# Hybrid model, two mixture-of-experts layers: expert results written to their tokens' rows inside the expert stage

## The chip, the cores and the metric

The kernel runs on one core of one Trainium2 chip, as one launch. The metric is device time in microseconds of that core. The timed runs shown for a kernel differ by some tenths of a per cent. The profile is of one further execution, taken by the hardware profiler.

## The reference, cut to what matters

Input `x` is 4 batches of 1024 tokens of 128 channels. Two attention layers with feed-forward and mixing parts come first. After them one layer is applied twice (`m0` and `m1` in the kernel, a single-head attention between them); only its end matters here: 16 experts, two per token, and at most `cap` tokens in each.

```python
# E, TOP_K, FFN = 16, 2, 256; CAP_FACTOR = 1.25; T = 4096 tokens, H_ = 128
logits = ln2 @ router_weight.T
...                                # the two largest of 16, softmax weights `gate`
cap = int(np.ceil(T * TOP_K / E * CAP_FACTOR))        # 640
...                                # pos: running number of the entry in its expert
keep = pos < cap
pos_c = jnp.where(keep, pos, cap)
buf = jnp.zeros((E, cap + 1, H_), dtype)
buf = buf.at[exp_idx, pos_c].add(ln2[tok] * keep[:, None].astype(dtype))
h1 = jax.nn.gelu(jnp.einsum('ech,efh->ecf', buf, moe_w1))
h2 = jnp.einsum('ecf,ehf->ech', h1, moe_w2)
out_ent = h2[exp_idx, pos_c] * (gate * keep.astype(dtype))[:, None]
moe_out = jnp.zeros((T, H_), dtype).at[tok].add(out_ent)
```

So every token row goes to two experts' buffers, and its two results come back, each times its gate, and are added.

## The kernel before, in words

The program is a row of blocks, one after another. A block holds one instruction list for each engine; no engine begins the next block before all engines have ended their list, so a block lasts as long as its slowest list, issue of DMAs included. Order inside a block is by semaphores written out by hand: `wait_ge(s, n)` holds the engine's whole queue until the counter `s` has reached n. Many counters are raised by hand at the start (`sem_inc`), so that the first rounds pass. 128 tokens are a tile (one token per partition); there are 32 tiles, and 8 chunks of 4 tiles. `xs` holds the running sum of all layers, `[128, 32, 128]`, in SBUF.

- **Start** (`constants`, `load_x`, `zero_buffers`, lines 63 to 120): POOL makes masks, SP loads `x`, then POOL clears a tile, and SP writes it in nine transfers of 576 KB over the experts' buffer `buf` and in one over the last 128 rows of `h2`. The layernorm of the first layer is the next block.
- **Routing** (`route`, from line 1688): VectorE finds the two experts of each token, its place in them, the gate and the row number `slot`, in a chain of small operations.
- **Dispatch** (`dispatch`, line 1800): POOL scatters `z` (the normalised tokens) into `buf`, 64 indirect DMAs of 128 rows of 512 B. The rows of `buf` are 16 experts x 640 slots, and spare rows behind them for tokens that found no place.
- **Experts** (`experts`, line 1872): 16 rounds, everything in two buffers. SP loads an expert's 640 rows `xe` (`rows`, line 1910) as soon as the buffer's last content has been transposed, and its two weights. TensorE transposes the five tiles (`turn`), ScalarE copies them with gain and bias to `xT`, TensorE multiplies (`first_products`), ScalarE applies Gelu, TensorE multiplies again (`last_products`). VectorE copies the result from PSUM to `ye` (line 2016) when POOL has freed the buffer (`s_free`). POOL stores `ye` to `h2` in one transfer (line 2026), waits for the store of the expert before and raises `s_free`. The order on TensorE, line 1998 on, is: first products of expert 2i+1, transposes of 2i+2, last products of 2i, first products of 2i+2, transposes of 2i+3, last products of 2i+1.
- **Combining** (`Combination`, line 1817): POOL gathers the two result rows of every token from `h2`, 64 indirect DMAs of 128 rows (line 1832), into a ring of 16 tiles. VectorE adds each, times its gate, to `xs` (line 1843). In `m0` this lies inside the next layernorm (`arriving`), chunk by chunk; in `m1` the chunks are stored as the output by SP (line 1868), and the program ends.

Of the kernel before, what the change touches and what calls it, by code (L numbers as in the profile page):

```python
# [13 lines left out]
U32 = mybir.dt.uint32  # L14
# [76 lines left out]
def zero_buffers(nc, k, scr):  # L91

    with ExitStack() as st:
        zeros = k.zeros
        made = Ctx(nc, st, "zero").sem("made")
        block = st.enter_context(nc.Block())

        @block.gpsimd
        def _(pool):
            pool.memset(zeros[:], 0.0).then_inc(made, 1)  # L100

        @block.sync
# [20 lines left out]
def layernorm(nc, k, tag, src, zdst=None, hT=None, gain=None, bias=None, add_to=None, arriving=None):  # L123
# [6 lines left out]
    with ExitStack() as st:  # L130
# [141 lines left out]
        @block.gpsimd  # L272
        def _(pool):
            if arriving:
                arriving.fetch(pool)
            if both:
                pool.sem_inc(s_cp, 2)
                with pool.Fori(0, NC // 2) as i:
                    for g in range(2):
                        ch = 2 * i + g  # L280
                        pool.wait_ge(s_zv, 2 * ch + 2)
                        pool.wait_ge(s_za, 2 * ch + 6)
                        pool.sem_inc(s_passed, 1)
                        pool.tensor_copy(zdst[:, ds(8 * i + 4 * g, 4), :], ring[:, g, :, :]).then_inc(s_cp, 1)
# [1174 lines left out]
RING = 16  # L1459


class GpsimdDmaSems:
# [3 lines left out]
    def __init__(self, c):  # L1466
        self.uses = 0
        self.scattered = c.sem("scattered")
        self.gathered = [c.sem(f"gathered{i}") for i in range(RING)]
        self.rows_stored = [c.sem(f"rows_stored{i}") for i in range(2)]  # L1470


def attention_and_experts(nc, k, tag, ins, scr, xs, finish):


    p = lambda n: ins["L1_ffn_" + n]
    with ExitStack() as outer:
        co = Ctx(nc, outer, tag)
        zt = co.sb("zt", [P, NT, P])
        hT = co.sb("hT", [P, N])  # L1480
        layernorm(nc, k, tag + "a", xs, zdst=zt)
        layernorm(nc, k, tag + "b", zt, hT=linear_view(hT), gain=p("ln1_weight"), bias=p("ln1_bias"))
# [8 lines left out]
        z = co.sb("z", [P, NT, P])  # L1491
        layernorm(nc, k, tag + "c", zt, zdst=z, hT=linear_view(hT), gain=p("ln2_weight"), bias=p("ln2_bias"), add_to=xs)
        gate = co.sb("gate", [P, 2, NT])
        slot = co.sb("slot", [P, 4, NT], U32)
        route(nc, k, tag + "r", hT, gate, slot)
        dispatch(nc, k, tag + "d", z, slot, scr.buf)
        experts(nc, k, tag + "e", p("ln2_weight"), p("ln2_bias"), scr.buf, scr.h2)
        with ExitStack() as st:
            finish(Combination(k, Ctx(nc, st, tag + "f"), gate, slot, scr.h2, xs))
        k.gp.uses += 1  # L1500
# [187 lines left out]
def route(nc, k, tag, hT, gate, slot):  # L1688


    with ExitStack() as outer:
# [3 lines left out]
        with ExitStack() as st:  # L1695
# [20 lines left out]
            @block.gpsimd  # L1716
            def _(pool):
                pool.iota(iota[:], pattern=[[1, NE]], base=0, channel_multiplier=0,
                          allow_small_or_imprecise_dtypes=True).then_inc(s_io, 1)
                pool.wait_ge(s_io, 1)  # L1720
                pool.iota(spare[:], pattern=[[P, 2 * NT]], base=SLOTS, channel_multiplier=1,
                          allow_small_or_imprecise_dtypes=True).then_inc(s_io, 1)

            @block.vector
            def _(dve):
# [14 lines left out]
                dve.wait_ge(s_io, 2)  # L1740
# [4 lines left out]
                assert steps[0] == 2 * NT + 4  # L1745
# [9 lines left out]
                assert steps[0] == 2 * NT + 9  # L1755
# [15 lines left out]
                step(dve.tensor_copy(slot[:, 0:2], rowf[:]))  # L1771
                step(dve.tensor_scalar(rowf[:], rowf[:], float(SLOTS), None, ALU.min))
                step(dve.tensor_copy(slot[:, 2:4], rowf[:]))

            @block.scalar
            def _(act):
                for ch in range(NC):
                    act.wait_ge(s_t, ch + 1)
                    act.activation(selT[:, ch * CH:(ch + 1) * CH], turned[:, ch % 4, :], ACT.Copy).then_inc(s_c, 1)
                act.wait_ge(s_dve, 2 * NT + 5)  # L1780
                act.activation(logits[:], logits[:], ACT.Exp).then_inc(s_exp, 1)

            @block.tensor
            def _(pe):

                pe.wait_ge(s_dve, 2 * NT + 4)
# [7 lines left out]
                pe.wait_ge(s_dve, 2 * NT + 9)  # L1794
# [5 lines left out]
def dispatch(nc, k, tag, z, slot, buf):  # L1800

    with ExitStack() as st:  # L1802
# [4 lines left out]
        def _(pool):  # L1807

            pool.wait_ge(k.zeroed, 16 * 10)
# [7 lines left out]
class Combination:  # L1817
# [3 lines left out]
    def __init__(self, k, c, gate, slot, h2, xs):  # L1821
        self.gate, self.slot, self.h2, self.xs = gate, slot, h2, xs
        self.rows = c.sb("rows", [P, RING, P])
        self.gathered, self.before = k.gp.gathered, 16 * (2 * NT // RING) * k.gp.uses
        self.added = c.sem("added")

    def fetch(self, pool):
        for u in range(2 * NT):
            if u >= RING:

                pool.wait_ge(self.added, u - RING + 1)
            pool.indirect_dma_start(self.rows[:, u % RING, :], None, self.h2, bass.IndirectOffsetOnAxis(  # L1832
                ap=self.slot[:, 2 + u % 2, u // 2:u // 2 + 1], axis=0)).then_inc(self.gathered[u % RING], 16)

    def add(self, dve, ch):

        for u in range(8 * ch, 8 * ch + 8):
            n, t = u % 2, u // 2
            dve.wait_ge(self.gathered[u % RING], self.before + 16 * (u // RING + 1))  # L1839
            if n:  # L1840

                dve.wait_ge(self.added, u)  # L1842
            dve.scalar_tensor_tensor(self.xs[:, t, :], self.rows[:, u % RING, :], self.gate[:, n, t:t + 1],  # L1843
                                     self.xs[:, t, :], ALU.mult, ALU.add).then_inc(self.added, 1)
        dve.wait_ge(self.added, 8 * ch + 8)


def combine_and_store(nc, combination, out):

    with ExitStack() as st:  # L1850
# [3 lines left out]
        @block.gpsimd  # L1854
        def _(pool):
            combination.fetch(pool)
# [15 lines left out]
def experts(nc, k, tag, gain, bias, buf, h2):  # L1872
# [3 lines left out]
    with ExitStack() as st:  # L1876
# [4 lines left out]
        xe = c.sb("xe", [P, 2, CT, P])  # L1881
# [8 lines left out]
        s_o, before = k.gp.rows_stored, 16 * (NE // 2) * k.gp.uses  # L1890
# [12 lines left out]
        def _(sp):  # L1903
# [58 lines left out]
        def _(pe):  # L1962
            def turn(e, g, pair):
# [3 lines left out]
                for t in range(CT):  # L1967
                    last = pe.transpose(turned[:, t * P:(t + 1) * P], xe[:, g, t, :], k.ident[:])
# [42 lines left out]
        def _(dve):  # L2011
            def step(e, g, _more):
                dve.wait_ge(s_y, e + 3)

                dve.wait_ge(s_free, e + 1)
                dve.tensor_copy(ye[:, g, :, :], y[:, 0:CAP].rearrange("p (t n) -> p t n", n=P)).then_inc(s_ye, 1)  # L2016

            over_experts(dve, step)

        @block.gpsimd  # L2020
        def _(pool):
            pool.sem_inc(s_free, 2)
            for e in range(NE):

                pool.wait_ge(s_ye, e + 2)
                pool.dma_start(h2[e * CAP:(e + 1) * CAP, :].rearrange("(t p) n -> p t n", p=P),
                               ye[:, e % 2, :, :]).then_inc(s_o[e % 2], 16)
                if e > 0:
                    pool.wait_ge(s_o[(e - 1) % 2], before + 16 * ((e - 1) // 2 + 1))
                    pool.sem_inc(s_free, 1)  # L2030
            pool.wait_ge(s_o[(NE - 1) % 2], before + 16 * (NE // 2))
# [207 lines left out]
class Scratch:  # L2239


    def __init__(self, nc):
# [8 lines left out]
        self.buf, self.h2 = d("buf", (SLOTS + 2 * N, P)), d("h2", (SLOTS + P, P))  # L2251
# [3 lines left out]
def program(nc, ins, out):  # L2255
# [3 lines left out]
    with ExitStack() as st:  # L2259
# [7 lines left out]
        k.zeroed = c.sem("buffers_zeroed")  # L2267
        k.gp = GpsimdDmaSems(c)
        k.zeros = c.sb("zeros", [P, 1152])
# [9 lines left out]
        zero_buffers(nc, k, scr)  # L2279
# [68 lines left out]
```

## Time and profile before

| | |
|---|---|
| timed runs | 3577.84 us median of 3 (3572.15 to 3581.93) |
| profiled execution, first to last instruction (its span) | 3582.5 us; the page gives no other time of it |
| busy: TensorE / VectorE / ScalarE / POOL | 2342.8 / 1919.4 / 1231.4 / 316.1 us |
| DMA: hardware queue (SP) / software queue (POOL) | 159.69 MB, 18.3% / 27.28 MB, 4.3% of 16 engines' span |
| expert stretch of `m0` | 2746 to 2852 us |
| combining stretch of `m0`, with its layernorm | 2852 to 2945 us |
| combining stretch of `m1`, to the end | 3490 to 3582 us |

Busy time is the time in which an engine's instructions ran; what holds a stage has to be read from that stage. The granted clock is the share of TensorE's full 2.4 GHz that the chip allowed (0.50 is 1.2 GHz). A DMA's landing is counted from its issue. POOL's time for a DMA is that of writing its descriptors, not that of moving its data.

### The profile page before, as it was taken

To read this page: it belongs to the slowest core of one execution; us is meant where nothing else is said; L and a number is where in the kernel's file an instruction comes from. 1 tells how busy PE (TensorE), PEld (TensorE's weight loads), DVE (VectorE), ACT (ScalarE), POOL (GpSimd) and SP (SyncE) were. 2 spreads that over 40 slices of the span, in tenths; PEclk is the share of its full clock that TensorE was granted. 3 is DMA by queue.
4 is the path that set the end of the run, shared out by engine and by line. 5 is a ranking of instruction groups with operands and counts; after the bars stand their busy time and mean duration, and the time that the engine had idled before them with its cause. 6 is when DMAs were issued, how large, how long until landed. Compare 5 with 4: busy or idle time off the path is not lost. (4 is left out here: it accounts for less than half of the span.)

```text
span 3582.5 us, 49449 instructions
## 1 busy us (share of the span) xinstructions
PE 2342.8 (65%) x14312; PEld 1251.4 (35%) x14312; DVE 1919.4 (54%) x4710; ACT 1231.4 (34%) x2019; POOL 316.1 (9%) x347
## 2 busy tenths in 40 slices
PE   4479999997651177689999999963222719413180
PEld 1124444443431155234444444442121516312060
DVE  4566666663358863655555565637730146775012
ACT  3325454454352244524443444413211313312040
POOL 0000000000000000000000000000024250002516
PEclk9769999999775588779999999986555959765595
DMA  3353545420100000521212111130002440000146
GB/s 112 96 103 60 96 77 96 77 56 18 35 3 1 0 7 7 167 58 46 52 46 56 44 55 45 40 115 1 1 17 73 129 42 1 2 1 10 59 143 70
DMA packets 149112, 189.62 MB, mean 53 GB/s; under 512 B 26816, under 2 KB 92096, under 8 KB 148800
## 3 DMA queue, kind: packets, MB, share of 16 engines
q1 hardware_dynamic: 137632, 159.69, 18.3%
q0 software_dynamic: 11264, 27.28, 4.3%
q8 instruction: 107, 1.75, 0.2%
q14 instruction: 109, 0.89, 0.1%
HBM read 126.73 MB, written 60.16 MB: 52 GB/s over the span
## 5 line engine op out<-in xcount | busy, mean ns | idle before, releaser
L697 DVE TENSOR_REDUCE at_mpart<-at_mx 128x1 f32<-128x512 f32 (+3 forms) x1536 | 794.1, 554 | 456.1 <-PE at_mx L564 276.8
L677 ACT ACTIVATE at_probs<-at_score 128x1024 f32<-128x1024 f32 (+7 forms) x1024 | 655.7, 650 | 886.9 <-PE at_score L602 554.9
L600 PE MATMUL at_score<-at_Q,at_K 96*128 96x512 bf16 (+7 forms) x1536 | 505.5, 333 | 27.2 <-issue 14.3
L564 PE MATMUL at_mx<-at_K,at_Q 96*128 96x512 bf16 (+7 forms) x1536 | 463.3, 344 | 88.2 <-DMA at_K<-k 36.9
L602 PE MATMUL at_score<-at_Q,at_K 98*128 98x512 bf16 (+7 forms) x1536 | 507.0, 331 | 0.0
L622 PE MATMUL at_outp<-at_probs,at_vop 128*32 128x512 f32 (+6 forms) x3072 | 445.2, 497 | 0.0
L564 PEld LDWEIGHTS at_mx<-at_K,at_Q 120*128 120x128 bf16 (+1 forms) x1536 | 150.5, 98 | 394.5 <-DVE at_mpart L697 265.4
L600 PEld LDWEIGHTS at_score<-at_Q,at_K 120*128 120x128 bf16 (+1 forms) x1536 | 150.9, 98 | 345.4 <-issue 182.9
L567 PE MATMUL at_mx<-g_maskqk,g_identb 128*128 128x128 bf16 x1024 | 231.0, 228 | 0.0
L605 PE MATMUL at_score<-g_maskkq,g_identb 128*128 128x128 bf16 x1024 | 225.5, 221 | 0.0
L622 PEld LDWEIGHTS at_outp<-at_probs,at_vop 128*32 128x32 f32 (+1 forms) x3072 | 126.2, 122 | 114.8 <-issue 84.3
L602 PEld LDWEIGHTS at_score<-at_Q,at_K 122*128 122x128 bf16 (+1 forms) x1536 | 152.0, 99 | 0.7
L786 POOL MEMSET n_spread<- 16x128 f32 (+1 forms) x2 | 0.7, 354 | 1555.2 <-POOLq L400 1555.2
L1812 POOL DMA_INDIRECT buf<-m_z,m_slot x128 | 122.8, 960 | 114.7 <-PEq L1802 76.3
L605 PEld LDWEIGHTS at_score<-g_maskkq,g_identb 128*128 128x128 bf16 x1024 | 101.5, 99 | 53.2 <-issue 3.8
L567 PEld LDWEIGHTS at_mx<-g_maskqk,g_identb 128*128 128x128 bf16 x1024 | 102.8, 100 | 21.0 <-issue 3.3
L2016 DVE COPY m0e_ye<-m0e_y 128x640 f32<-128x640 f32 x16 | 13.2, 825 | 177.3 <-PE m0e_y L1988 177.3
L2016 DVE COPY m1e_ye<-m1e_y 128x640 f32<-128x640 f32 x16 | 13.2, 825 | 177.1 <-PE m1e_y L1988 177.1
L754 DVE COPY at_osb<-at_outp 128x1024 f32<-128x1024 f32 x48 | 58.8, 1225 | 85.5 <-PE at_outp L622 85.5
L1308 PE MATMUL wkv_out<-wkv_wo,wkv_y 128*128 128x128 f32 x64 | 15.1, 431 | 127.6 <-DVE wkv_y L1295 127.6
L222 ACT ACT_TABLE_LOAD x11 | 14.1, 1283 | 219.7 <-PEq L56 147.6
L545 POOL MEMSET at_K<- 2x8192 bf16 (+1 forms) x2 | 8.7, 4360 | 774.3 <-POOLq L883 774.3
(453 smaller groups left out, 3470.6 us busy)
## 6 DMA issues: line engine op xcount, KB each, us to landing
at_Q<-q SPq DMA_DIRECT2D x192, 128.0 KB, 2.9
at_Q<-qr SPq DMA_DIRECT2D x72, 256.0 KB, 7.1
at_K<-kr SPq DMA_DIRECT2D x72, 256.0 KB, 8.8
q<-p_pieces SPq DMA_DIRECT2D x40, 384.0 KB, 3.3
at_K<-k SPq DMA_DIRECT2D x168, 64.0 KB, 2.3
o<-at_osb SPq DMA_DIRECT2D x64, 128.0 KB
n_oc<-o SPq DMA_DIRECT2D x8, 1024.0 KB, 5.1
at_Q<-q SPq DMA_DIRECT2D x96, 64.0 KB
```

Source lines behind the costliest of these rows:

```text
L564: last = pe.matmul(bank[:, 0:hi - lo], Q0[0:R, g % 4, j, qt * P:(qt + 1) * P], K0[0:R, g % 4, j % KG, lo:hi], start=True, stop=not diag)
L567: last = pe.matmul(bank[:, hi - lo - P:hi - lo], k.identb[:], k.maskqk[:], start=False, stop=True)
L600: pe.matmul(bank, K0[0:R0, g % 4, j % KG, kb * P:(kb + 1) * P], Q0[0:R0, g % 4, j, lo:hi], start=True, stop=False)
L602: last = pe.matmul(bank, K1[0:R1, g % 2, j % KG, kb * P:(kb + 1) * P], Q1[0:R1, g % 2, j, lo:hi], start=False, stop=not diag)
L605: last = pe.matmul(bank[:, 0:P], k.identb[:], k.maskkq[:], start=False, stop=True)
L622: last = pe.matmul(outp[M * j:M * (j + 1), half, lo - half * CH:CH], vop[:, g % 2, kb, j % VG, :], probs[:, kb % 2, j, lo:hi], start=(kb = ...
L677: act.activation(probs[:, kb % 2, j, kb * P:T], src, ACT.Exp, scale=cf.scale).then_inc(s_exp, 1)
L697: dve.reduce_max(mpart[:, part, j, qt:qt + 1], mx[:, u % 2, 0:w], AX).then_inc(s_mxf, 1)
L754: dve.tensor_copy(osb[:, g % 2, :], outp[:].rearrange("p h t -> p (h t)")).then_inc(s_oev, 1)
L1308: last = pe.matmul(out[:, t * P:(t + 1) * P], y[:, t * P:(t + 1) * P], wo[:], start=True, stop=True)
L1812: pool.indirect_dma_start(buf, bass.IndirectOffsetOnAxis(ap=slot[:, n, t:t + 1], axis=0), z[:, t, :], None).then_inc(s_sc, 16)
L2016: dve.tensor_copy(ye[:, g, :, :], y[:, 0:CAP].rearrange("p (t n) -> p t n", n=P)).then_inc(s_ye, 1)
```

## The change

- Rows grow from 128 to 130 numbers (`ROW`): behind a token's data stand its number and its first expert. `z` and `xe` have the longer rows. There are two buffers `buf`, one for each use.
- `back` takes the place of `h2`. Its first 4096 rows are for the results of the tokens' first experts, the next 4096 for those of the second, and behind them every slot of the experts has a row of its own, its home.
- The start fills more: both buffers are cleared (32 transfers of 640 rows, 512 B each with a step of 520 B), the first 8192 rows of `back` (13 transfers), and POOL writes into the two last numbers of every slot its home row (two transfers of 10240 pieces of 8 B).
- In the expert stage VectorE works out for each slot the row of `back` (`target`): token number, plus 4096 if this isn't the token's first expert; in an unused slot the home row. POOL writes `ye` by five indirect DMAs instead of one store. SP's load of rows waits for `target` as well.
- Combining reads both halves of `back` in whole chunks, two transfers of 256 KB a chunk, four chunks in flight, issued by SP in `m0` and by ScalarE's queue in `m1`.

The diff, cut to its core:

```diff
-def zero_buffers(nc, k, scr):
+def fill_buffers(nc, k, scr):
 ...
+            pool.wait_ge(made, 3)
+            for buf in scr.bufs:
+                pool.dma_start(buf[0:SLOTS, P:ROW].rearrange("(t p) a -> p t a", p=P), home[:]).then_inc(k.homed, 16)
         @block.sync
         def _(sp):
-            sp.wait_ge(made, 1)
-            for i in range(9):
-                sp.dma_start(scr.buf[0:SLOTS + P, :].rearrange("(p a) n -> p (a n)", p=P)[:, i * 1152:(i + 1) * 1152],
-                             zeros[:]).then_inc(k.zeroed, 16)
-            sp.dma_start(scr.h2[SLOTS:SLOTS + P, :], zeros[:, 0:P]).then_inc(k.zeroed, 16)
+            sp.wait_ge(made, 2)
+            for buf in scr.bufs:
+                for e in range(NE):
+                    sp.dma_start(buf[e * CAP:(e + 1) * CAP, 0:P].rearrange("(p a) n -> p a n", p=P),
+                                 zeros[:].rearrange("p (a n) -> p a n", n=P)).then_inc(k.zeroed, 16)
+            for i in range(13):
+                lo, hi = i * 5, min(i * 5 + 5, 2 * N // P)
+                sp.dma_start(scr.back[lo * P:hi * P, :].rearrange("(p a) n -> p (a n)", p=P),
+                             zeros[:, 0:(hi - lo) * P]).then_inc(k.zeroed, 16)
+ROW = P + 2
 ...
 def layernorm(...):
         def _(sp):
+            if arriving:
+                arriving.fetch(sp)
 ...
         def _(pool):
-            if arriving:
-                arriving.fetch(pool)
 ...
 def route(nc, k, tag, hT, gate, slot, z):
+                pool.iota(z[:, :, P:P + 1], pattern=[[P, NT], [0, 1]], base=0, channel_multiplier=1,
+                          allow_small_or_imprecise_dtypes=True).then_inc(s_io, 1)
+                step(dve.tensor_copy(z[:, :, P + 1:ROW], idxf[:, :, 0:1]))
-                step(dve.tensor_copy(slot[:, 0:2], rowf[:]))
-                step(dve.tensor_scalar(rowf[:], rowf[:], float(SLOTS), None, ALU.min))
-                step(dve.tensor_copy(slot[:, 2:4], rowf[:]))
+                step(dve.tensor_copy(slot[:], rowf[:]))
 ...
 class Combination:
-    def fetch(self, pool):
-        for u in range(2 * NT):
-            if u >= RING:
-                pool.wait_ge(self.added, u - RING + 1)
-            pool.indirect_dma_start(self.rows[:, u % RING, :], None, self.h2, bass.IndirectOffsetOnAxis(
-                ap=self.slot[:, 2 + u % 2, u // 2:u // 2 + 1], axis=0)).then_inc(self.gathered[u % RING], 16)
+    def fetch(self, eng):
+        for ch in range(NC):
+            if ch >= 4:
+                eng.wait_ge(self.added, 8 * (ch - 3))
+            for n in range(2):
+                eng.dma_start(self.rows[:, ch % 4, n, :, :], self.back[n * N:(n + 1) * N, :].rearrange(
+                    "(t p) c -> p t c", p=P)[:, 4 * ch:4 * ch + 4, :]).then_inc(self.loaded[ch % 4], 16)
     def add(self, dve, ch):
-        for u in range(8 * ch, 8 * ch + 8):
-            n, t = u % 2, u // 2
-            dve.wait_ge(self.gathered[u % RING], self.before + 16 * (u // RING + 1))
+        dve.wait_ge(self.loaded[ch % 4], 32 * (ch // 4 + 1))
+        for n in range(2):
             if n:
-                dve.wait_ge(self.added, u)
-            dve.scalar_tensor_tensor(...)
+                dve.wait_ge(self.added, 8 * ch + 4)
+            for t in range(4):
+                dve.scalar_tensor_tensor(...)
 ...
 def experts(nc, k, tag, gain, bias, buf, back):
         def _(sp):
+            sp.sem_inc(s_tg, 2)
             def rows(e, g):
                 sp.wait_ge(s_t, e + 1)
+                sp.wait_ge(s_tg, e + 1)
                 sp.dma_start(xe[:, g, :, :], buf[ds(e * CAP, CAP), :].rearrange("(t p) n -> p t n", p=P)).then_inc(s_in[g], 16)
         @block.vector
         def _(dve):
-            def step(e, g, _more):
+            for e in range(NE):
+                g = e % 2
+                dve.wait_ge(s_in[g], 16 * (e // 2 + 1))
+                dve.wait_ge(s_free, e + 1)
+                dve.tensor_scalar(place[:, g, :], xe[:, g, :, P + 1], float(e), float(N), ALU.not_equal,
+                                  ALU.mult).then_inc(s_pl, 1)
+                dve.wait_ge(s_pl, e + 1)
+                dve.tensor_tensor(target[:, g, :], place[:, g, :], xe[:, g, :, P], ALU.add).then_inc(s_tg, 1)
                 dve.wait_ge(s_y, e + 3)
-                dve.wait_ge(s_free, e + 1)
                 dve.tensor_copy(ye[:, g, :, :], y[:, 0:CAP].rearrange("p (t n) -> p t n", n=P)).then_inc(s_ye, 1)
         @block.gpsimd
         def _(pool):
             pool.sem_inc(s_free, 2)
             for e in range(NE):
+                pool.wait_ge(s_tg, e + 3)
                 pool.wait_ge(s_ye, e + 2)
-                pool.dma_start(h2[e * CAP:(e + 1) * CAP, :].rearrange("(t p) n -> p t n", p=P),
-                               ye[:, e % 2, :, :]).then_inc(s_o[e % 2], 16)
+                for t in range(CT):
+                    pool.indirect_dma_start(back, bass.IndirectOffsetOnAxis(ap=target[:, e % 2, t:t + 1], axis=0),
+                                            ye[:, e % 2, t, :], None).then_inc(s_o[e % 2], 16)
                 if e > 0:
-                    pool.wait_ge(s_o[(e - 1) % 2], before + 16 * ((e - 1) // 2 + 1))
+                    pool.wait_ge(s_o[(e - 1) % 2], before + 16 * CT * ((e - 1) // 2 + 1))
                     pool.sem_inc(s_free, 1)
```

## Rows read from the trace of the kernel before

**Rows 1.** Busy time by stretch: columns in the first line (x: instructions)

```profile
core 0: us, PE busy (x) PEld busy (x) DVE busy (x) ACT busy (x) POOL busy (x), PEclk, DMA share, GB/s
...
2746.00:2852.00 106.00, 86.63 (x528) 67.32 (x528) 13.20 (x16) 41.27 (x39) 13.88 (x16) 0.92 0.48 139
2852.00:2945.00 93.00, 8.88 (x32) 5.71 (x32) 39.78 (x168) 13.90 (x33) 60.70 (x64) 0.50 0.49 45
...
3490.00:3582.00 92.00, 0.00 (x0) 0.00 (x0) 22.62 (x64) 0.00 (x0) 61.13 (x64) 0.50 0.59 69
```

**Rows 2.** Timeline, expert stretch of m0: start, duration, engine, line, operation, [idle before]

```profile
2746.29 0.38 SPq L1913 DMA_DIRECT2D m0e_xe<-buf  x1
...
2749.63 1.33 PE L1968 MATMUL m0e_turned<-g_ident,m0e_xe 128*128 128x128 f32 x5 [98.59 <-DMA m0e_xe<-buf]
...
2759.55 2.07 PE L1977 MATMUL m0e_pre<-m0e_xT,m0e_w 128*128 128x512 f32 x2 [2.99 <-ACT m0e_xT L1946]
...
2767.78 0.82 DVE L2016 COPY m0e_ye<-m0e_y 128x640 f32<-128x640 f32 x1 [111.52 <-PE m0e_y L1988]
...
2768.91 0.92 POOL L2026 DMA_DIRECT2D h<-m0e_ye  x1 [30.64 <-DVE m0e_ye L2016]
...
2769.65 0.71 PE L1968 MATMUL m0e_turned<-g_ident,m0e_xe 128*128 128x128 f32 x5
...
2770.19 2.40 PE L1988 MATMUL m0e_y<-m0e_w,m0e_act 128*128 128x128 f32 x20
...
2845.93 0.82 DVE L2016 COPY m0e_ye<-m0e_y 128x640 f32<-128x640 f32 x1 [2.65 <-PE m0e_y L1988]
```

**Rows 3.** Line 1913, the load of an expert's rows: issue to landing

```profile
DMA to landing us min/median/max: 2.9/3.2/4.0
```

**Rows 4.** Timeline of the start

```profile
14.74 9.40 SPq L106 DMA_DIRECT2D buf<-g_zeros  x9
24.18 1.24 SPq L108 DMA_DIRECT2D h<-g_zeros  x1
25.96 0.88 DVE L184 BATCH_NORM_STATS2 l0ln_stats<-g_xs 128x6 f32<-128x128 f32 x4 [25.96 <-PEq L93]
```

**Rows 5.** Timeline of dispatch in m0, two of its 64 scatters

```profile
2659.03 0.96 POOL L1812 DMA_INDIRECT buf<-m_z,m_slot  x1 [0.30 <-issue]
2660.30 0.96 POOL L1812 DMA_INDIRECT buf<-m_z,m_slot  x1 [0.31 <-issue]
```

**Rows 6.** Timeline of routing in m0, a small VectorE operation

```profile
2654.03 0.20 DVE L1763 TENSOR_SCALAR m0rs_keep<-m0rs_place 128x64 f32<-128x64 f32 x1
```

**Rows 7.** Busy time by stretch, inside the expert stretch; columns as in rows 1

```profile
2760.00:2765.00 5.00, 5.00 (x13) 2.93 (x13) 0.00 (x0) 0.79 (x1) 0.00 (x0) 0.50 0.01 4
2785.00:2795.00 10.00, 9.40 (x65) 7.56 (x63) 1.30 (x2) 5.28 (x5) 1.46 (x2) 1.00 0.62 177
```

**Rows 8.** DMA issues: count, size of one, median us to landing

```profile
ffn_w<-in_L_ffn_w SPq DMA_DIRECT2D x4, 256.0 KB, 2.9
```

**Rows 9.** Groups by line, combining stretch of m0: busy us, mean ns | idle before

```profile
L1843 DVE SCALAR_TENSOR_TENSOR g_xs<-m0f_rows,m_gate,g_xs 128x128 f32<-128x128 f32 x64 | 22.8, 357 | 53.2 <-DMA m0f_rows<-h,m_slot 51.8
```

**Rows 10.** Timeline of the first layernorm, two successive chunks on VectorE

```profile
37.28 0.86 DVE L184 BATCH_NORM_STATS2 l0ln_stats<-g_xs 128x6 f32 x4
...
39.72 0.86 DVE L184 BATCH_NORM_STATS2 l0ln_stats<-g_xs 128x6 f32 x4
```

**Rows 11.** Line 1868, the store of an output chunk: issue to landing

```profile
DMA to landing us min/median/max: 2.3/3.4/10.3
```

**Rows 12.** DMA queue over 2852 to 2945: packets, MB, share of 16 engines

```profile
q0 software_dynamic: 2048, 4.20, 48.5%
```

**Rows 13.** DMA queue of POOL over 2746 to 2852, the experts' stores

```profile
q0 software_dynamic: 1536, 5.24, 18.0%
```

**Rows 14.** DMA queue of SP over 14.5 to 30, the zeroing

```profile
q1 hardware_dynamic: 1440, 5.37, 87.1%
```

**Rows 15.** DMA queue of SP over 3214 to 3219, two loads of 128 numbers

```profile
q1 hardware_dynamic: 288, 0.00, 2.6%
```

More of the change, by code:

```diff
@@ L1468, in __init__ @@
         self.scattered = c.sem("scattered")
-        self.gathered = [c.sem(f"gathered{i}") for i in range(RING)]
-        self.rows_stored = [c.sem(f"rows_stored{i}") for i in range(2)]
+        self.returned = [c.sem(f"returned{i}") for i in range(2)]
 def attention_and_experts(nc, k, tag, ins, scr, xs, finish):
@@ L1490, in attention_and_experts @@
             project_tokens(nc, k, tag + "o", q, k.ins["proj_T"], zt)
-        z = co.sb("z", [P, NT, P])
-        layernorm(nc, k, tag + "c", zt, zdst=z, hT=linear_view(hT), gain=p("ln2_weight"), bias=p("ln2_bias"), add_to=xs)
+        z = co.sb("z", [P, NT, ROW])
+        layernorm(nc, k, tag + "c", zt, zdst=z[:, :, 0:P], hT=linear_view(hT), gain=p("ln2_weight"), bias=p("ln2_bias"), add_to=xs)
         gate = co.sb("gate", [P, 2, NT])
[L1494 to L1497, printed above, removed]
+        slot = co.sb("slot", [P, 2, NT], U32)
+        route(nc, k, tag + "r", hT, gate, slot, z)
+        dispatch(nc, k, tag + "d", z, slot, scr.bufs[k.gp.uses])
+        experts(nc, k, tag + "e", p("ln2_weight"), p("ln2_bias"), scr.bufs[k.gp.uses], scr.back)
         with ExitStack() as st:
-            finish(Combination(k, Ctx(nc, st, tag + "f"), gate, slot, scr.h2, xs))
+            finish(Combination(Ctx(nc, st, tag + "f"), gate, scr.back, xs))
         k.gp.uses += 1
@@ L1744, in _ @@
                 step(dve.tensor_tensor(both[:], one[:, 0], one[:, 1], ALU.add))
-                assert steps[0] == 2 * NT + 4
+                assert steps[0] == 2 * NT + 5
                 step(dve.tensor_tensor(logits[:], logits[:], top[:, :, 0:1].broadcast_to([P, NT, NE]), ALU.subtract))
@@ L1754, in _ @@
                 step(dve.tensor_tensor_scan(cum[:], selT[:], selT[:], 0.0, ALU.add, ALU.max))
-                assert steps[0] == 2 * NT + 9
+                assert steps[0] == 2 * NT + 10
                 for n in range(2):
@@ L1784, in _ @@
             def _(pe):
-                pe.wait_ge(s_dve, 2 * NT + 4)
+                pe.wait_ge(s_dve, 2 * NT + 5)
                 for ch in range(NC):
@@ L1807, in _ @@
         def _(pool):
-            pool.wait_ge(k.zeroed, 16 * 10)
+            pool.wait_ge(k.zeroed, 16 * FILLED)
+            pool.wait_ge(k.homed, 32)
             for t in range(NT):
@@ L1817, with __init__ @@
 class Combination:
[L1821 to L1824, printed above, removed]
+    def __init__(self, c, gate, back, xs):
+        self.gate, self.back, self.xs = gate, back, xs
+        self.rows = c.sb("rows", [P, 4, 2, 4, P])
+        self.loaded = [c.sem(f"loaded{i}") for i in range(4)]
         self.added = c.sem("added")
-    def fetch(self, pool):
-        for u in range(2 * NT):
-            if u >= RING:
-                pool.wait_ge(self.added, u - RING + 1)
-            pool.indirect_dma_start(self.rows[:, u % RING, :], None, self.h2, bass.IndirectOffsetOnAxis(
-                ap=self.slot[:, 2 + u % 2, u // 2:u // 2 + 1], axis=0)).then_inc(self.gathered[u % RING], 16)
+    def fetch(self, eng):
[5 more added lines that the diff above has]
+                    "(t p) c -> p t c", p=P)[:, 4 * ch:4 * ch + 4, :]).then_inc(self.loaded[ch % 4], 16)
     def add(self, dve, ch):
-        for u in range(8 * ch, 8 * ch + 8):
-            n, t = u % 2, u // 2
-            dve.wait_ge(self.gathered[u % RING], self.before + 16 * (u // RING + 1))
+        dve.wait_ge(self.loaded[ch % 4], 32 * (ch // 4 + 1))
+        for n in range(2):
             if n:
-                dve.wait_ge(self.added, u)
-            dve.scalar_tensor_tensor(self.xs[:, t, :], self.rows[:, u % RING, :], self.gate[:, n, t:t + 1],
-                                     self.xs[:, t, :], ALU.mult, ALU.add).then_inc(self.added, 1)
+                dve.wait_ge(self.added, 8 * ch + 4)
+            for t in range(4):
+                dve.scalar_tensor_tensor(self.xs[:, 4 * ch + t, :], self.rows[:, ch % 4, n, t, :],
+                                         self.gate[:, n, 4 * ch + t:4 * ch + t + 1], self.xs[:, 4 * ch + t, :],
+                                         ALU.mult, ALU.add).then_inc(self.added, 1)
         dve.wait_ge(self.added, 8 * ch + 8)
@@ L1852, in combine_and_store, with _ @@
         block = st.enter_context(nc.Block())
-        @block.gpsimd
-        def _(pool):
-            combination.fetch(pool)
+        @block.scalar
+        def _(act):
+            combination.fetch(act)
         @block.vector
@@ L1869, in _, with experts @@
             sp.wait_ge(stored, 16 * NC)
-def experts(nc, k, tag, gain, bias, buf, h2):
+def experts(nc, k, tag, gain, bias, buf, back):
     CT = CAP // P
@@ L1880, in experts @@
         w2 = c.sb("w2", [P, 2, 2, P])
-        xe = c.sb("xe", [P, 2, CT, P])
+        xe = c.sb("xe", [P, 2, CT, ROW])
+        place = c.sb("place", [P, 2, CT])
+        target = c.sb("target", [P, 2, CT], U32)
         xT = c.sb("xT", [P, 2, CAP])
@@ L1889, in experts @@
         s_in, s_w1, s_w2 = ([c.sem(f"{n}_loaded{i}") for i in range(2)] for n in ("rows", "w1", "w2"))
-        s_o, before = k.gp.rows_stored, 16 * (NE // 2) * k.gp.uses
+        s_o, before = k.gp.returned, 16 * CT * (NE // 2) * k.gp.uses
+        s_pl, s_tg = c.sem("place"), c.sem("target")
         s_t, s_xT, s_pre, s_g, s_y, s_ye = (c.sem(n) for n in ("turned", "xT", "pre", "gelu", "out", "out_copied"))
@@ L1967, in turn @@
                 for t in range(CT):
-                    last = pe.transpose(turned[:, t * P:(t + 1) * P], xe[:, g, t, :], k.ident[:])
+                    last = pe.transpose(turned[:, t * P:(t + 1) * P], xe[:, g, t, 0:P], k.ident[:])
                 last.then_inc(s_t, 1)
@@ L2250, in __init__ @@
         self.m = d("m", (2, 2, 4 * T), BF16)
-        self.buf, self.h2 = d("buf", (SLOTS + 2 * N, P)), d("h2", (SLOTS + P, P))
+        self.bufs = [d(f"buf{i}", (SLOTS + 2 * N, ROW)) for i in range(2)]
+        self.back = d("back", (3 * N + SLOTS, P))
         self.wvo = d("wvo", (512, P))
@@ L2267, in program @@
         k.zeroed = c.sem("buffers_zeroed")
+        k.homed = c.sem("slots_homed")
         k.gp = GpsimdDmaSems(c)
-        k.zeros = c.sb("zeros", [P, 1152])
+        k.zeros = c.sb("zeros", [P, CAP])
+        k.home = c.sb("home", [P, SLOTS // P, 2])
         constants(nc, k)
```

23 lines of the change are left out of this document (13 added, 10 removed).

## The prediction

> **What bounds the kernel now.** The change touches five stretches, so I read stages and not the whole: first busy time by stretch [rows 1], where the reader is to see two different limits. In the expert stretch TensorE is busy 86.6 of 106 us at a granted clock of 0.92 of full speed, while POOL works 13.9 us. In the two combining stretches (93 and 92 us) TensorE does next to nothing and POOL issues 64 gathers, busy 60.7 and 61.1 us with gaps between them; that issue is the stage. Then I followed one expert in order of time [rows 2]: the copy out of PSUM, 0.31 us after its end the one store on POOL, meanwhile the next expert's products. From the first copy (2767.78) to the sixteenth (2845.93) are 78.15 us, 5.2 us an expert. Rows for expert e+2 are requested as soon as expert e is transposed, a whole expert before they are needed, so their 3 us of landing [rows 3] hide. Last I read the start [rows 4], where VectorE begins only when SP has issued its last zeroing transfer.
>
> **Experts: the wait that is added.** Four orders have to be laid together. (1) POOL raises `s_free` at the end of turn e, behind the five indirect writes of e. (2) VectorE computes `target` of e+1 only after the copy of e (it is one queue) and after `s_free` reaches e+2; the counter starts at 2, so that means POOL's turn e is over. (3) SP issues the rows of e+3 only when `target` of e+1 is there; both weight loads that follow stand behind that wait on SP. (4) TensorE's order is last products of e, first products of e+2, transposes of e+3, last products of e+1; so the last products of e+1 stand behind the rows of e+3, and VectorE's copy of e+1 behind them. That closes a ring, once per expert: copy, five writes, target, row load, transposes, last products, copy. What was hidden for a whole expert is now in series. Its steps:
> - copy 0.82, to POOL 0.31 [rows 2];
> - five indirect writes. Scatters of dispatch, the same kind of instruction, start 1.27 us apart and take 0.96 [rows 5]: 4 x 1.27 + 0.96 = 6.0;
> - two tiny VectorE operations, 0.20 each for a larger tile [rows 6], with their waits 0.5 (0.3 to 0.6), and 0.1 to SP;
> - issue of the rows to the first transpose 3.34 [rows 2]; landing was 2.9 to 4.0 [rows 3];
> - five transposes 1.33 in the first, slow ones, 0.71 later [rows 2];
> - twenty last products 2.40 at the high clock [rows 2], at the transposes' slow pace (1.33/5) 5.3;
> - to the copy 0.13.
>
> Which pace? In 2760 to 2765, behind a wait of TensorE of 2.99 us [rows 2], the granted clock was 0.50 (1.2 GHz) though TensorE was busy throughout; in the steady part it was 1.00 [rows 7]. In the ring TensorE waits about as long or longer each time, so I take 1.33 for the transposes and 4.1 for the products (mostly the slow pace). Sum 16.6 us; with every low end 13.6, with every high end 18.7. All of it is on the path: first products, Gelu and the weights fit beside POOL's 6 us.
>
> Per use: copy 0 to copy 1 has no wait on POOL (`s_free` starts at 2), 0.82 + 0.5 + 0.1 + 3.34 + 1.33 + 4.1 + 0.13 = 10.3. Copies 1 to 13 are twelve rings, 199.6. Experts 14 and 15 load nothing more, but their copies stand behind `target`, so behind POOL: 2 x (0.82 + 0.31 + 6.0 + 0.5) = 15.3. Together 225.2 for 78.15, +147. Behind the last copy five writes (6.0) replace a store of 0.92 [rows 2], +5. Two uses: **+304** (low ends +232, high ends +354).
>
> **Combining: what goes.** In the first use the stretch lasted 93 us [rows 1]. Now two loads of 256 KB a chunk, four chunks at once, from SP, which has nothing else in that layernorm; such loads land in 2.9 us [rows 8], say 3.5 for the pair. Then VectorE sets the end: 8 adds of 0.357 [rows 9] with waits 3.1, and a layernorm chunk, which alone takes 2.4 [rows 10]: 8 x 5.5 = 44, and 3.5 of tail: 51, **-41**. In the second use the same without layernorm, the loads on ACT's idle queue: 3.5 + 8 x 3.1 + a store of 2.3 at best [rows 11] = 31 for 92, **-61**. Per 512 B row a gather held its DMA engine 0.485 x 93 x 16 / 8192 = 88 ns [rows 12], plain stores 0.18 x 106 x 16 / 10240 = 30 ns [rows 13]. At 30 the 8192 rows need 15 us and hide; at 88 they need 45, which the first use still nearly hides and the second doesn't: up to +17. At best the pair saves 110.
>
> **The start.** Before: ten zeroing transfers, 5.37 MB in large pieces, issued 14.74 to 25.42, VectorE at 25.96 [rows 4]; 0.87 of 15.5 us [rows 14], so 398 GB/s. SP was held at the pace of the transfers (1.04 us each). Now three parts, all ahead of the same point: 32 transfers of 640 rows of 512 B with a step of 520, 20480 rows; 13 transfers of `back`, 4.2 MB in pieces of 2.5 KB, 10.6 us at 398 GB/s; and on POOL two transfers of 10240 pieces of 8 B. The nearest row for a 512 B write is the store, 30 ns: 20480 x 30 / 16 = 38 us (88: 113). No row shows 8 B pieces in such number: 4 B loads kept an engine busy 0.026 x 5 x 16 / 288 = 7 ns [rows 15], a gathered row 88. Between them I take the store's 30, POOL's plain kind: 38 us (9 to 113). From 14.9 (POOL's clear, as before), less some 5 us still in flight when SP is through: 14.9 + 38 + 10.6 + 38 - 5 = 96.5, against 25.96: **+70**. If SP isn't held at all, 45 issues of 0.38 (the row load's, [rows 2]) give 32: +6. With 88 ns for both, +220.
>
> The stores behind those 30 ns began at multiples of 512 B; with a step of 520 most pieces don't, and no row here shows such a write. The Trainium skill ("DMA: Bandwidth & Descriptors", How a descriptor splits into AXI transactions) says that a descriptor which doesn't start 256 B-aligned pays for an added transaction, three for two here; by it the zeroing would be 57 us and not 38, an estimate.
>
> **At nothing.** In the routing two fewer small VectorE operations and one more (0.2 us back), and an iota on POOL, which waits there anyway; in dispatch scattered rows of 520 B for 512, hidden by POOL's issue every 1.27 us [rows 5]: 128 rows at 30 ns on 16 engines are 0.24 us, and without that cover two hundredths of it would be added.
>
> **Sum**, on the profiled span of 3582.5: +304 - 102 + 70 = +272, 3854. The span lies 4.7 above the median of the timed runs (3577.84), so 3850.
>
> **Rivals.**
> - *Faster: the ring doesn't close.* If SP's wait on `target` were met an expert earlier than I read from the counters, the rows would again land in time, and an expert would cost what POOL needs, 5 x 1.27 + 0.3 = 6.6: some +22 per use and the +5. With the start at its low end: 54 - 102 + 6 = -42, 3536; with +70, 3600. The sign turns where the two stretches together lose what combining gains: with the start at +6 at 8.2 us an expert (96 us over 32 experts, on 5.2). For it: POOL and the load are each short against what combining saves. Against: the order of VectorE's queue, and even without any writes load, transposes and products in series are 3.34 + 0.71 + 2.40 = 6.5. 4%.
> - *Light ring and cheap start.* Clock high, landing 2.9, SP not held: 232 - 102 + 6 = +136, 3714. For it: each low end occurs in rows; against: clock 0.50 behind waits. Under 3740, 7%.
> - *Dear start.* 88 ns for both kinds of piece: 3850 + 150 = 4000. For it: tiny pieces are unknown; against: 88 belongs to gathers. Over 3945, 9%.
> - *Misaligned rows cost half again* (45 ns, between 30 and 88): zeroing +19, and the 640 rows of each load, 40 to an engine, 40 x 15 ns = 0.6 longer in 24 rings, +14: 3883. The skill's rule above would do this. 20%.
> - *The end doesn't do what it says:* reads at 88 ns a row, +17: 3867. 5%.
> - The forecast itself, 3850, with 3780 to 3920 of its own: 55%.
>
> The range 3740 to 3945 leaves out the first three, 20%. A measurement of this kernel tells about 0.3% from no change; only the first rival can end there or below: faster 0.03, same 0.01, slower 0.96.
>
> **What will show it.** Right: copies some 16 us apart in both expert stretches, POOL with five indirect writes between copy and `target`, TensorE waiting for the row load at its transposes, granted clock well under 0.92; combining 51 and 31 us; VectorE's first instruction near 96 us. Wrong: copies under 8 us apart, or TensorE's transposes never waiting for `xe`, or a first VectorE instruction before 40.

## The result and the profile after

The changed kernel takes 3755.19 us (median of 4 runs, 3748.17 to 3758.74), the kernel before 3577.75 in the same comparison: a ratio of 1.0494, 95% interval 1.0481 to 1.0508. The change costs some 177 us. Its profiled execution has a span of 3754.8 us, against 3582.5 before.

Busy time by stretch of the changed kernel: experts and combining of m0, then of m1. It answers to [rows 1].

```profile
core 0: us, PE busy (x) PEld busy (x) DVE busy (x) ACT busy (x) POOL busy (x), PEclk, DMA share, GB/s
2825.00:3030.00 205.00, 115.03 (x528) 94.25 (x528) 18.42 (x48) 42.69 (x39) 76.61 (x80) 0.75 0.24 72
3030.00:3078.00 48.00, 8.90 (x32) 5.74 (x32) 35.09 (x168) 13.92 (x33) 0.00 (x0) 0.50 0.30 88
3518.00:3726.00 208.00, 117.97 (x528) 96.34 (x528) 18.42 (x48) 42.69 (x39) 76.59 (x80) 0.75 0.24 71
3726.00:3755.00 29.00, 0.00 (x0) 0.00 (x0) 18.24 (x64) 0.00 (x0) 0.00 (x0) 0.50 0.73 218
```

The expert stretch is twice as long with the same 528 matmuls, the granted clock in it is 0.75 instead of 0.92, and no engine fills it: TensorE 115 of 205 us, POOL 76.6. So a chain of waits bounds it. The combining stretches are half and a third of what they were, with POOL idle. Laid end to end between the same marks of the two traces (first VectorE instruction, first issue of expert rows, first combining load, first load of the next stage, end), the difference is:

| stretch | before, us | after, us | difference |
|---|---|---|---|
| start, to the first VectorE instruction | 25.96 | 106.82 | +80.9 |
| experts of m0, with their tail | 106.3 | 208.1 | +101.8 |
| combining and layernorm of m0 | 93.2 | 45.1 | -48.1 |
| experts of m1, with their tail | 106.3 | 211.0 | +104.7 |
| combining of m1, to the end | 91.6 | 25.0 | -66.6 |

They sum to +172.7; the spans differ by 172.3, so what lies between these stretches kept its length, in sum, to half a microsecond. The marks that are not shown elsewhere, of the kernel before and then of the changed kernel:

```profile
2852.60 1.03 POOL L1832 DMA_INDIRECT m0f_rows<-h,m_slot  x1 [4.69 <-SPq L130]
2945.76 0.34 SPq L2063 DMA_DIRECT2D sh_w<-in_L_attn_b_Wq  x1
3384.61 0.38 SPq L1913 DMA_DIRECT2D m1e_xe<-buf  x1
3490.88 1.03 POOL L1832 DMA_INDIRECT m1f_rows<-h,m_slot  x1 [4.66 <-PEq L1850]
```

```profile
2825.86 0.38 SPq L1933 DMA_DIRECT2D m0e_xe<-buf  x1
3079.06 0.35 SPq L2089 DMA_DIRECT2D sh_w<-in_L_attn_b_Wq  x1
3518.77 0.38 SPq L1933 DMA_DIRECT2D m1e_xe<-buf  x1
3729.76 13.97 ACTq L1846 DMA_DIRECT2D m1f_rows<-back  x16
```

The timeline of the changed kernel follows: the start, the first copy of m0, one turn of the ring in m0, the last experts of m0 and its combining (start, duration, engine, line, operation, idle before).

```profile
14.68 82.02 SPq L114 DMA_DIRECT2D buf<-g_zeros  x32
96.74 9.54 SPq L118 DMA_DIRECT2D back<-g_zeros  x13
106.82 0.87 DVE L201 BATCH_NORM_STATS2 l0ln_stats<-g_xs 128x6 f32<-128x128 f32 x4 [106.82 <-PEq L93]
...
2847.27 0.82 DVE L2042 COPY m0e_ye<-m0e_y 128x640 f32<-128x640 f32 x1 [17.61 <-PE m0e_y L2008]
...
2893.30 0.82 DVE L2042 COPY m0e_ye<-m0e_y 128x640 f32<-128x640 f32 x1 [9.01 <-PE m0e_y L2008]
...
2894.88 0.96 POOL L2052 DMA_INDIRECT back<-m0e_ye,m0e_target  x1 [6.67 <-DVE m0e_ye L2042]
...
2896.14 0.96 POOL L2052 DMA_INDIRECT back<-m0e_ye,m0e_target  x1 [0.30 <-issue]
2896.59 0.17 DVE L2037 TENSOR_SCALAR m0e_place<-m0e_xe 128x5 f32<-128x5 f32 x1 [2.47 <-POOLq L2056]
2896.80 0.17 DVE L2040 TENSOR_TENSOR m0e_target<-m0e_place,m0e_xe 128x5 uint32<-128x5 f32 x1
...
2897.20 0.37 SPq L1933 DMA_DIRECT2D m0e_xe<-buf  x1
...
2899.94 0.96 POOL L2052 DMA_INDIRECT back<-m0e_ye,m0e_target  x1 [0.30 <-issue]
...
2900.56 1.33 PE L1988 MATMUL m0e_turned<-g_ident,m0e_xe 128*128 128x128 f32 x5 [5.13 <-DMA m0e_xe<-buf]
...
2901.68 4.47 PE L2008 MATMUL m0e_y<-m0e_w,m0e_act 128*128 128x128 f32 x20
...
2906.19 0.82 DVE L2042 COPY m0e_ye<-m0e_y 128x640 f32<-128x640 f32 x1 [9.22 <-PE m0e_y L2008]
...
3007.12 0.96 POOL L2052 DMA_INDIRECT back<-m0e_ye,m0e_target  x1 [7.32 <-DVE m0e_ye L2042]
...
3014.82 0.82 DVE L2042 COPY m0e_ye<-m0e_y 128x640 f32<-128x640 f32 x1
...
3024.80 0.96 POOL L2052 DMA_INDIRECT back<-m0e_ye,m0e_target  x1 [0.30 <-issue]
3034.00 4.53 SPq L1846 DMA_DIRECT2D m0f_rows<-back  x7
...
3041.41 2.31 DVE L1857 SCALAR_TENSOR_TENSOR g_xs<-m0f_rows,m_gate,g_xs 128x128 f32<-128x128 f32 x8
...
3046.08 2.31 DVE L1857 SCALAR_TENSOR_TENSOR g_xs<-m0f_rows,m_gate,g_xs 128x128 f32<-128x128 f32 x8
```

The ring is there: copy (2893.30), target, row load, transposes before which TensorE sat idle for 5.13 us until the rows came, last products, copy (2906.19). In [rows 2] the steady transposes waited for nothing. But `target` starts at 2896.59, 3.29 us after the copy, when only the second of POOL's five writes has begun; the fifth begins at 2899.94. VectorE's wait names POOL's queue (POOLq), not a write. From the first copy of m0 to the sixteenth are 167.55 us, where [rows 2] had 78.15 and the forecast 225.2. Twelve rings take 12.41 each on average (11.4 to 13.3), copy 0 to copy 1 9.30, and the last two intervals 4.43 and 4.85.

Landing of the changed kernel's loads, by their lines: an expert's rows (line 1933, to lay beside [rows 3]), then the combining rows of m0.

```profile
DMA to landing us min/median/max: 3.0/3.4/3.9
...
DMA to landing us min/median/max: 2.6/3.6/5.2
```

Both are short: the row load costs what it did, it is only no longer hidden, and the 256 KB loads of combining keep ahead of VectorE, whose chunks of eight adds start 4.67 apart.

### The profile page after: what moved, and what is told of

Read it like the earlier page. It is cut to its first block and busy times, and to the rows that moved or that the text cites. A ratio compares the mean times of both kernels' runs of the same rounds, so it can differ in the third digit from the quotient of the medians.

```text
span 3754.8 us, 49530 instructions
## 1 busy us (share of the span) xinstructions
PE 2402.6 (64%) x14312; PEld 1307.4 (35%) x14312; DVE 1919.2 (51%) x4772; ACT 1234.0 (33%) x2019; POOL 328.5 (9%) x353
## 5 line engine op out<-in xcount | busy, mean ns | idle before, releaser
L1988 PE MATMUL m0e_turned<-g_ident,m0e_xe 128*128 128x128 f32 x80 | 20.6, 421 | 162.4 <-DMA m0e_xe<-buf 162.4
L1988 PE MATMUL m1e_turned<-g_ident,m1e_xe 128*128 128x128 f32 x80 | 20.4, 419 | 162.5 <-DMA m1e_xe<-buf 162.5
L2052 POOL DMA_INDIRECT back<-m1e_ye,m1e_target x80 | 76.6, 957 | 134.4 <-DVE m1e_ye L2042 76.2
## 6 DMA issues: line engine op xcount, KB each, us to landing
buf<-g_zeros SPq DMA_DIRECT2D x32, 320.0 KB, 11.4
```

The source lines that it names most:

```text
L2052: pool.indirect_dma_start(back, bass.IndirectOffsetOnAxis(ap=target[:, e % 2, t:t + 1], axis=0), ye[:, e % 2, t, :], None).then_inc(s_o[e ...
```

## The experiments

Each of these kernels but the one with both changes together was timed once, so its time has no interval; the effects are tens of us. Where nothing else is said, the comparison is with the changed kernel's 3755.19.

**The counter raised by POOL's engine.** The question is whether the ring is short because POOL's queue raises `s_free` before the five writes have run.

```diff
-                    pool.sem_inc(s_free, 1)
+                    pool.memset(mark[:, e:e + 1], 0.0).then_inc(s_free, 1)
```

> The counter that frees the buffers (s_free) is raised by a one-element memset on POOL instead of by POOL's queue. Theory A (POOL's queue runs ahead of its indirect writes and raises the counter when only the second of five has begun): the memset runs behind the five writes, so target comes some 4 us later in each ring; copies 16.5 us apart instead of 12.4, 24 rings, about +100 us, 3855. Rival B (the counter already waits for all five writes, and the 2.5 us between copy and target are something else, VectorE's own wait or the semaphore's way): copies stay 12.4 apart, 3755 within 15.

It took 3873.46 us, 118 more than the changed kernel, where the theory had about 100. Timeline of one ring of this kernel:

```profile
2892.63 0.82 DVE L2043 COPY m0e_ye<-m0e_y 128x640 f32<-128x640 f32 x1 [8.62 <-PE m0e_y L2009]
...
2899.26 0.95 POOL L2053 DMA_INDIRECT back<-m0e_ye,m0e_target  x1 [0.30 <-issue]
2900.21 0.12 POOL L2057 MEMSET m0e_mark<- 128x1 f32 x1
2900.43 0.17 DVE L2038 TENSOR_SCALAR m0e_place<-m0e_xe 128x5 f32<-128x5 f32 x1 [6.98 <-POOL m0e_mark L2057]
```

The memset starts the moment the fifth write ends, and `target` follows, now 7.80 us after the copy. Rings become 17.02 (forecast 16.6) and the copies of m0 span 229.8 (forecast 225.2). A ring grew by 4.6 us and not by 4, and the last two copies, which the theory had left out, by 3.7 and 3.2. One engine instruction in place of a queue instruction restores the ring as it was forecast, so this accounts for the ring's error.

**A target of its own for each expert.** `target` no longer waits for `s_free`; the copy does.

```diff
-        target = c.sb("target", [P, 2, CT], U32)
+        target = c.sb("target", [P, NE, CT], U32)
...
-                dve.wait_ge(s_free, e + 1)
                 dve.tensor_scalar(place...
...
                 dve.wait_ge(s_y, e + 3)
+                dve.wait_ge(s_free, e + 1)
                 dve.tensor_copy(ye...
```

> Every expert has its own place and target, so target no longer waits for POOL; it still stands behind the copy on VectorE. Theory A (target waits 2.47 us for POOL's early release, the rest of the ring is the row load and the products): target right behind the copy, copies 9.9 us apart, 24 rings x 2.5 = -59 us, 3696. Rival B (the 2.5 us are not POOL's): no change, 3755. Had the forecast been right (POOL's wait is 6 us of the ring) it would be copies near 10.5 from 16.6.

It took 3651.52 us, 104 less than the changed kernel and 45 below what was expected of the theory. Rings are 8.27 us on average. Timeline of this kernel, one ring:

```profile
2862.01 0.82 DVE L2042 COPY m0e_ye<-m0e_y 128x640 f32<-128x640 f32 x1 [8.15 <-PE m0e_y L2008]
...
2862.75 0.16 DVE L2036 TENSOR_SCALAR m0e_place<-m0e_xe 128x5 f32<-128x5 f32 x1
...
2866.66 0.77 PE L1988 MATMUL m0e_turned<-g_ident,m0e_xe 128*128 128x128 f32 x5 [2.53 <-DMA m0e_xe<-buf]
...
2867.26 2.41 PE L2008 MATMUL m0e_y<-m0e_w,m0e_act 128*128 128x128 f32 x20
```

The expert stretch by busy time, from just before the first copy to some 7 us behind the last (columns as above, the granted clock behind POOL), of the changed kernel and of this one:

```profile
2846.00:3022.00 176.00, 102.40 (x488) 86.06 (x487) 18.08 (x46) 36.50 (x33) 73.73 (x77) 0.78 0.24 74
2842.00:2968.00 126.00, 85.23 (x490) 68.78 (x489) 16.91 (x46) 36.50 (x33) 73.28 (x77) 0.90 0.34 103
```

With POOL out of it the ring still stands: `target` follows the copy on VectorE's one queue, and TensorE waits 2.53 us for the rows instead of 5.13. What was missed is the clock: over these stretches, cut alike in both kernels, it is granted at 0.90 and not 0.78 (means between its two levels, 0.50 for 1.2 GHz and 1.00 for 2.4 GHz). In every ring the transposes take 0.77 instead of 1.33, so the products begin 0.60 behind their start instead of 1.12; and from there to the copy it is 3.1 us on average instead of 4.0 (2.41 of products in the ring shown, 4.03 in the one before it). That is about 0.5 + 0.9 us a ring, 35 in 24 rings, most of the 45. That the shorter wait is what keeps the clock up is the reading that fits; no run tries it by itself.

**Targets ahead of the copy.** As the last, and `target` of e+1 is worked out before the copy of e, so that row loads are asked for an expert early again.

```diff
+            aim(0)
             for e in range(NE):
+                if e + 1 < NE:
+                    aim(e + 1)
                 dve.wait_ge(s_y, e + 3)
+                dve.wait_ge(s_free, e + 1)
                 dve.tensor_copy(ye...
```

(`aim(e)` holds the two instructions that make `target` of e.)

> As the run with own targets, and target of expert e+1 is worked out ahead of the copy of e. Theory A (the ring through the row load is the whole loss of the expert stretch): the load hides again and an expert costs what POOL's five writes need, 5 x 1.26 = 6.3 to 6.6; copies 16 in about 97 us instead of 167, both uses -140, with the end behind POOL about 3610. Rival C (the scattered writes themselves hold up the loads in the DMA engines): copies stay 9 us or more apart, at most -80, 3675 or more.

It took 3594.85 us, 160 less than the changed kernel and 15 below what was expected of the theory. Timeline of this kernel, one set of transposes and three copies of the steady part:

```profile
2860.03 0.71 PE L1988 MATMUL m0e_turned<-g_ident,m0e_xe 128*128 128x128 f32 x5
...
2875.48 0.82 DVE L2047 COPY m0e_ye<-m0e_y 128x640 f32<-128x640 f32 x1 [4.89 <-POOLq L2061]
...
2881.80 0.82 DVE L2047 COPY m0e_ye<-m0e_y 128x640 f32<-128x640 f32 x1 [5.02 <-POOLq L2061]
...
2888.10 0.82 DVE L2047 COPY m0e_ye<-m0e_y 128x640 f32<-128x640 f32 x1 [5.00 <-POOLq L2061]
```

And its expert stretch by busy time, cut as in the run before:

```profile
2840.00:2940.00 100.00, 76.62 (x488) 60.47 (x486) 17.76 (x44) 35.09 (x33) 73.75 (x77) 0.96 0.41 124
```

The transposes wait for nothing, the clock is 0.96, and the copies of m0 span 91.1 us, about 6.3 apart in the steady part. The copy now waits for POOL: five writes at 1.26 us apart are the next bound, 6.3 against the 5.2 of [rows 2]. Rival C falls with it, since the rows land in 3.3 us at the median beside the scattered writes. So the order in which `target` is made, not the five writes, was most of what the two expert stages lost: 160 of 206.5 us.

**The fill moved.** The 45 transfers of SP and POOL's two are issued in the block of the wkv recurrence, near 1073 us.

```diff
-        fill_buffers(nc, k, scr)
+        k.scr = scr
...
             sp.dma_start(td[:, 2:3], ...
+            fill_sync(sp, k, k.scr, s_made)
```

> The whole fill (45 transfers of SP, two of POOL) is issued inside the block of the time mixing's scan, in which SP and POOL wait 141 us, instead of ahead of the first layernorm. If the start costs what the trace shows (VectorE begins at 106.8, and at 14 without a fill): -92 us, 3663. If the scan's block suffers from the transfers, or the first layers waited for something else anyway, less: 3700 or more.

It took 3662.05 us, 93 less, as expected; VectorE's first instruction is at 13.80, and 106.82 - 13.80 = 93.0. The whole price of the start was its place: SP issues the zeroed rows between 1073 and 1154 there, and the time fell by all that the start had cost.

**Both together.** The early targets with the moved fill (the stage that its expectation calls the first attention stage is the wkv recurrence).

> Own targets, worked out ahead of the copy, and the fill issued inside the first attention stage, together. The two gains were measured in stages that lie 2700 us apart and share no queue at the time, so they should add: from the changed kernel's 3755.2, less 160 (targets early, 3594.9) and less 93 (fill moved, 3662.1), gives 3502, or 0.979 of the kernel before. If the fill, now running beside the attention stage, delays that stage's own loads when nothing else changes, it already did so in the run with the fill alone, so that rival (gains overlap) would need a shared wait and would show 3530 or more. Copies of the expert stage 6.3 us apart as in the run before, first VectorE instruction near 14.

3503.66 us (median of 4 runs, 3502.32 to 3504.47): 0.9788 of the kernel before, 95% interval 0.9771 to 0.9804. The two gains add to within 2 us, and this version beats both kernels. The copies of m0 span 91.0 us, VectorE begins at 14.09. Against the kernel before that is some -12 at the start, -115 in combining, and for each use +13 of copies and +12.5 of tail, with tail and combining as in the changed kernel: -76, where -75 was measured. (This kernel's own trace has +12.8 and +12.9 for the tails, and 45.0 and 26.1 us of combining.) What its trace still shows as bounds of the expert stretch are POOL's 6.3 us an expert and the tail.

**The fill's parts by themselves.** The same 16 transfers of zeroed rows, repeated after the fill into rows 520 B apart, then 1024 B apart, then contiguous, then one transfer of 10,240 pieces of 8 B.

```diff
+            for i, dst in enumerate([scr.bufs[0], scr.wide, scr.tight]):
+                for e in range(NE):
+                    sp.dma_start(dst[e * CAP:(e + 1) * CAP, 0:P]..., zeros).then_inc(done[i], 16)
+                sp.wait_ge(done[i], 16 * NE)
...
+            pool.dma_start(scr.bufs[0][0:SLOTS, P:ROW]..., k.home[:]).then_inc(k.homed, 16)
```

> Repeats pieces of the fill by themselves after it, each waited for before the next: first the 16 transfers of zeroed rows to one buffer of 520 B rows, then 16 of the same shape to 512 B pieces of rows 1024 B apart, then 16 to contiguous rows of 512 B, then one transfer of 10,240 pieces of 8 B; it leaves out nothing. Theory M (the 520 B step makes a row of 512 B dear, and that is where the start's extra cost over the forecast lies): first group 28 to 33 us (about 48 ns a row), second and third 17 to 20 us (30 ns), home pieces at most 13. Theory H (the rows cost the same at any step; the 8 B pieces, which ran on a second queue beside them, made the difference): the three groups within 10% of each other at 17 to 21 us, home pieces 19 us or more. The whole is 75 to 100 us above the changed kernel's 3755.

The whole took 3869.94 us, 115 above the changed kernel, where 75 to 100 was expected. Timeline of this kernel, the zeroed rows of the fill itself and then the four groups one after the other:

```profile
14.40 93.69 SPq L114 DMA_DIRECT2D buf<-g_zeros  x32
...
127.57 27.86 SPq L135 DMA_DIRECT2D buf<-g_zeros  x16
164.94 16.81 SPq L135 DMA_DIRECT2D wide<-g_zeros  x16
184.98 12.05 SPq L135 DMA_DIRECT2D tight<-g_zeros  x16
199.99 3.29 POOL L142 DMA_DIRECT2D buf<-g_home  x1 [147.16 <-SPq L124]
```

Since each group waits for the one before, the starts give their times: 37.4, 20.0 and 15.0 us. All four take 93.7 us, to VectorE's first instruction at 221.24. Of the 21 beyond them, 10 are the wait for the fill's last landings, and 11 lie in the fill itself, whose 32 transfers took 93.69 us here and 82.02 in the changed kernel; why is open. SP's DMA queue in this kernel over the first two groups, 127 to 165 and 165 to 185 (packets, MB, share of 16 engines):

```profile
q1 hardware_dynamic: 10500, 5.25, 111.5%
q1 hardware_dynamic: 10496, 5.24, 90.9%
```

POOL's DMA queue over the fourth group, 200 to 221:

```profile
q0 software_dynamic: 176, 0.08, 28.2%
```

The same number of 512 B packets takes nearly twice as long where the rows lie 520 B apart: 37.4 x 16 / 10240 = 58 ns a row, against 20.0 x 16 / 10240 = 31 ns at 1024 B. The contiguous rows went as 2304 larger packets, so their 15 us are no price of a 512 B piece. Whether the step itself or the starts off the multiples of 512 B make a row dear, no run separates. The 8 B pieces, alone, landed 20.5 us after their issue; they went as 176 packets that kept the engines busy in only 28.2% of the time, so by these records 20.5 us is the way to their landing and not work of the engines; what fills the rest is open. Theory M is right on the cause and low on its size (28 to 33 expected, 37.4 measured) and on the home pieces (at most 13 expected). Theory H falls in part: the step matters, though the home pieces land as late as it said.

## Why the prediction was right, and where its sizes were wrong

The forecast was 3850, with a range of 3740 to 3945; 3755 is in it, near its lower end. The stages, the ring and every sign were right; one link of the ring was not, and that the time still fell in the range is in part luck: the copies alone, 115 shorter than forecast, would have put it at 3735. By step:

- **Ring, 16.6 us: 12.41.** The step that failed is the first of the four orders: that POOL raises `s_free` *behind* the five writes. It was read from the program's order, where `sem_inc` stands last. In the trace POOL's queue raises it while the engine still has about three and a half writes to run. The five writes' 6.0 us, with copy and hand-off 7.1 from copy to `target`, were 3.29 in the ring shown. The rest held: target to load 0.61 (0.6), load to transposes 3.36 (3.34), transposes 1.33 (1.33; the products begin 1.12 behind their start), and from the products' start to the copy 4.0 on average, 4.51 in the ring shown (4.1). Over m0, 225.2 became 167.55; the engine's memset in place of the queue's count gave 229.8. No rival had this mechanism; the light ring had 13.6, for other reasons.
- **Last two copies, 7.63 each: 4.43 and 4.85**, by the same error: the writes no longer held `target`.
- **Tail, +5: +12.5.** The same error, paid back: copies ran ahead of POOL, so fifteen of its writes run back to back from 3007.12, and the last begins 9.98 us after the last copy. Before, the store began 1.12 after it; that is +8.9. From the last write to the next stage's first load are another 9.2 us, where the store had 5.6; what the 3.6 more are is open.
- **Combining, -41 and -61: -48.1 and -66.6.** The loads landed in 3.6 us at the median and plain reads hid, so "reads at 88 ns" falls. Eight adds take 2.31 us and not 3.1: without a wait for each gather they run one behind the other, and a chunk of the first use takes about 4.66 and not 5.5. (The forecast's own 93 - 51 is 42, not 41.)
- **Start, +70: +80.9, right by two errors that cancel.** The zeroed rows were put at 38 us for both buffers; by themselves they are 2 x 37.4 = 75. The home pieces were put in series at 38; they are 20.5 a buffer by themselves, but ran beside the zeroing on POOL's queue, and SP's 82.0 us in the changed kernel leave them some 7, a remainder that holds for that execution alone: the same transfers took 93.7 in the last experiment. `back` took 9.54 (10.6).
- **The rival of misaligned rows** (20%) was right for the writes of the fill and too low: 58 ns, not 45. For the expert loads it fell: rows of 520 B land in 3.4 us at the median, 0.2 more than in [rows 3] and not 0.6. The rule of the Trainium skill ("DMA: Bandwidth & Descriptors", How a descriptor splits into AXI transactions) has the direction for these writes; by its three transactions for two the zeroed rows would be 57 us, an estimate, and the runs show 75.
- **The ring that doesn't close** (4%) is refuted for the change as it is, and describes the kernel with early targets well: 6.3 us an expert there, for its 6.6.

Against the forecast, with m1's ring and tail taken like m0's, that is two times -57.7 for the copies, +7.5 for each tail, -7 and -6 in combining, +11 at the start, and +3 because m1's experts took that much longer than m0's: -99 of the forecast's +272, or +173.

## What to carry to other kernels

When a stage is given a wait, lay the engines' orders side by side until they close: a small instruction that comes behind a wait on its queue can pull a hidden load into the chain, and making it one turn earlier, each in a place of its own, gave back 160 of 177 us here. Ask of each release which part of an engine raises it, the queue or the engine: here the queue's count came before the work that is written ahead of it, and an instruction of the engine did not. And preparation such as a fill costs by its place: the same transfers cost 93 us at the start and nothing that the time shows beside a stage that leaves the queues free.

## What the runs showed of the hardware

- POOL's queue passes indirect writes that the engine has still to run: released by the queue's count, VectorE began 3.35 us before the fifth write (2896.59 and 2899.94); released by a memset's, it began behind the fifth write's end (2899.26 + 0.95 = 2900.21, and 2900.43).
- 10,240 writes of 512 B with a step of 520 B took 37.4 us, 58 ns a row on each of 16 engines; with a step of 1024 B 20.0 us, 31 ns.
- 10,240 pieces of 8 B, one transfer of POOL, landed 20.5 us after their issue, though the engines were busy with them in only 28.2% of the time from 200 to 221.
- In a chain where TensorE waits some 5 us an expert for its rows, the granted clock from the first copy to some 7 us behind the last was 0.78; with waits of some 2.5 us it was 0.90, and with none at the transposes 0.96. These are means between 0.50 (1.2 GHz) and 1.00 (2.4 GHz).
